# An attention block with one V projection ahead of the first scores and one order for units 0 and 1

## What was changed

On TensorE, projection 16 moves from behind the first scores to in front of them. Projections 22 and 23 move from behind the third scores (`scores(2)`) to between the two pairs of turnings of unit 1, where unit 0 has projections 20 and 21. On ScalarE, in unit 1 the copy of turning 0 now comes ahead of the exponentials of unit 2 and the evacuation of projections 22 and 23; the copy of turning 2 stays behind them. VectorE's program is unchanged, and so is the amount of work.

```diff
@@ tensor engine @@
                             project(i)
                             if i in parts:
                                 second_pe(pe, v, parts[i])
+                        project(EARLY)
                         scores(0)
-                        for i in range(EARLY, EARLY + 4):
+                        for i in range(EARLY + 1, EARLY + 4):
                             project(i)
                         scores(1)
                         for u in range(NH):
                             if u and u + 1 < NH:
                                 scores(u + 1)
-                                if u == 1:
-                                    project(EARLY + 6)
-                                    project(EARLY + 7)
                             turn(u, 0)
                             turn(u, 1)
-                            if u == 0:
-                                project(EARLY + 4)
-                                project(EARLY + 5)
+                            if u < 2:
+                                project(EARLY + 4 + 2 * u)
+                                project(EARLY + 5 + 2 * u)
                             if u >= 2:
                                 values(u - 2)
                             turn(u, 2)
@@ scalar engine @@
                         for i in range(EARLY + 1, EARLY + 4):
                             evacuate(i)
                         for u in range(NH):
-                            if u + 1 < NH and u != 0:
+                            if 2 <= u < NH - 1:
                                 exps(u + 1)
-                                if u == 1:
-                                    evacuate(EARLY + 6)
-                                    evacuate(EARLY + 7)
                             i, q = u // 2, u % 2
                             for m in (0, 2):
-                                if u == 0 and m == 2:
-                                    exps(1)
-                                    evacuate(EARLY + 4)
-                                    evacuate(EARLY + 5)
+                                if u < 2 and m == 2:
+                                    exps(u + 1)
+                                    evacuate(EARLY + 4 + 2 * u)
+                                    evacuate(EARLY + 5 + 2 * u)
                                 act.wait_ge(p_tp, TT * u + m + 1)
```

## What the kernel has to compute

```python
Q = (x @ Wq.T).reshape(b, n, H, R)      # H = 8 heads, R = 64
K = (x @ Wk.T).reshape(b, n, H, R)
V = (x @ Wv.T).reshape(b, n, H, d)      # d = 256
attn = jnp.einsum('bnhr,bmhr->bhnm', Q, K)
attn = jax.nn.softmax(attn, axis=-1)
out = jnp.einsum('bhnm,bmhd->bnd', attn, V)
```

## Where the time went without the edit

| what | us |
|---|---|
| median of 3 runs | 4081.73 (4080.09 to 4091.97) |
| the profiled execution, its own time | 4086.61 |
| its span | 4084.9 |
| TensorE busy | 3392.4 (83%) |
| VectorE busy | 2431.3 (60%) |
| ScalarE busy | 1473.6 (36%) |
| mean granted TensorE clock | 0.922 of full |

### Profiler output for the unedited kernel

How to read it: one execution, slowest core, us unless ns; L and a number is a source line. 1 busy time by engine, 2 the same in 40 slices (tenths; PEclk the granted TensorE clock), 3 DMA queues, 4 the chain that set the end, 5 groups by cost and what they waited for, 6 DMA issues and landing times. The chain is left out here.

```text
span 4084.9 us, 36479 instructions
## 1 busy us (share of the span) xinstructions
PE 3392.4 (83%) x10444; PEld 1698.0 (42%) x10445; DVE 2431.3 (60%) x3024; ACT 1473.6 (36%) x2742; POOL 616.1 (15%) x753
## 2 busy tenths in 40 slices
PE   4778787878787876679969999999999999977991
PEld 1233333333333332246634444444444444436771
DVE  4599999999999999722214253434343434443335
ACT  1535354545444443123314232323323232323440
POOL 0000101010101010223300010110101010106771
PEclk9899898988998898789979999999999999988996
DMA  2122222222222222332220000010101010125447
GB/s 77 48 72 82 73 81 74 81 76 86 70 85 69 85 65 76 108 141 66 66 94 17 24 28 25 26 40 11 48 8 46 5 46 5 46 125 168 152 148 274
DMA packets 160949, 297.59 MB, mean 73 GB/s; under 512 B 27618, under 2 KB 84578, under 8 KB 159586
## 3 DMA queue, kind: packets, MB, share of 16 engines
q1 hardware_dynamic: 136914, 236.09, 18.1%
q0 software_dynamic: 20352, 57.17, 3.8%
q10 hardware_dynamic: 3600, 3.35, 0.2%
HBM read 202.37 MB, written 94.16 MB: 73 GB/s over the span
## 5 line engine op out<-in xcount | busy, mean ns | idle before, releaser
L1135 PE MATMUL ps<-hs,ident 128*128 128x512 f32 x1024 | 563.6, 702 | 231.2 <-DVE hs L1243 231.1
L1237 DVE TENSOR_TENSOR_SCAN hs<-dA,hs 128x2048 f32<-128x2048 f32 x128 | 565.5, 4418 | 7.4 <-DVE hs L1229 0.9
L394 POOL COPY rows<-new_slot 128x64 f32<-128x64 f32 x48 | 34.1, 739 | 2974.5 <-DVE new_pl L520 2962.1
L1135 PEld LDWEIGHTS ps<-hs,ident 128*128 128x128 f32 x1024 | 224.0, 225 | 558.0 <-issue 280.6
L1821 PE MATMUL ps<-pT,V 128*128 128x512 f32 x1024 | 449.3, 593 | 7.0 <-DVE pT L1929 7.0
L1193 ACT ACTIVATE dA<-dl,w_An 128x511 f32<-128x511 f32 x512 | 326.1, 709 | 339.9 <-DVE hs L1237 338.2
L1229 DVE TENSOR_TENSOR hs<-u,bb 128x2048 f32<-128x2048 f32 x128 | 292.5, 2285 | 12.5 <-PE ps L1135 11.5
L1243 DVE TENSOR_TENSOR hs<-hs,cb 128x2048 f32<-128x2048 f32 x128 | 290.1, 2267 | 0.0
L1821 PEld LDWEIGHTS ps<-pT,V 128*128 128x128 f32 x1024 | 190.2, 190 | 226.8 <-issue 218.1
L1366 POOL DMA_INDIRECT slots<-og,idt x232 | 241.8, 1042 | 273.7 <-DVE og L1454 197.6
L1872 ACT ACTIVATE pp<-ps,nm 128x512 f32<-128x512 f32 x256 | 172.3, 685 | 221.7 <-DVE nm L1913 211.9
(11 more groups left out here) (288 smaller groups left out, 5076.6 us busy)
## 6 DMA issues: line engine op xcount, KB each, us to landing
bb<-bcd SPq DMA_DIRECT2D x128, 256.0 KB, 3.4
cb<-bcd SPq DMA_DIRECT2D x128, 256.0 KB
xg<-sorted SPq DMA_DIRECT2D x232, 136.0 KB, 2.1
slots<-zeros SPq DMA_DIRECT2D x136, 128.0 KB, 1.8
mb<-modd SPq DMA_DIRECT2D x64, 256.0 KB, 4.1
qrg<-slots SPq DMA_DIRECT2D x16, 1024.0 KB, 8.0
rg<-slots SPq DMA_DIRECT2D x36, 256.0 KB, 3.5
w_Lr<-in_Lora SPq DMA_DIRECT2D x9, 576.0 KB, 3.7
```

The costliest lines, as they stand in the source:

```text
L1135: ins = pe.matmul(ps[:, j, :], ident[:, :], m.hs[:, N % 3, j, :], start=False, stop=(N % NS == NS - 1))
L1237: dve.tensor_tensor_scan(state, m.dA[:, N % 2].rearrange("p j t -> p (j t)"), state, 0.0, ALU.mult, ALU.add).then_inc(s_h, 1)
```

## A guess before measuring

TensorE was taken to bound the kernel where the change acts. Per block 4.4 + 0.5 - 0.4 = 4.5 us, times eight 36 us faster, gave 4046 us, range 4038 to 4060 us; faster 0.94, same 0.04, slower 0.02.

## Measured

New time over old: 0.9927, so faster.

The kernel with the change took 4056.9 us (median of 5 runs, 4046.68 to 4060.99) against 4083.0 us before (5 runs, 4080.09 to 4091.97). The ratio is 0.9927, 95% interval [0.9917, 0.9938], which is 30 us faster (25 to 34) over all runs; the two medians are 26 us apart. The profiled execution took 4060.99 us, 25.6 us less than the one before (4086.61 us). Its span was 4059.2 us and its mean granted clock 0.928.

A forecast was written before the change was run, and what follows sets the result against it.

The forecast's parts named there:

- the 2.8 us wait in unit 1: Attention blocks, before unit 1's late turnings: TensorE waits for a ScalarE copy; the new order removes 2.8 us a block.
- less 0.4 us: Per-block deduction; the text explains up to 0.3 us, returning as a wait at the third scores or first values.
- 90% or more busy: Second half of the kernel: TensorE is 90% or more busy and bounds it where the change acts.
- The lower clock after the wait: Unit 1, eight transposes and eight score matmuls: they ran slow after the wait; 1.6 us more a block to win.
- The early projection: Before the first scores: a projection fills the 0.69 us wait, but first scores start 1.1 us later; gain about 0.5 us.
- a chain of exponentials without slack: Attention blocks, all units: late exponentials keep TensorE in short waits at low clock, 5.5 us more a block; slower 0.02.
- Its 4090 us: Kernel time if the slackless chain holds: 5.5 us more per block and the 4.5 us lost; slower 0.02.

## Afterwards

### Why the prediction was nearly right, and where it was off

- **Which wait, and who makes it.** The prediction held that TensorE bounds the attention blocks and that the 2.8 us wait in unit 1 is not VectorE's, which the profile's list of waits names, but that of a ScalarE copy queued behind four exponentials and two evacuations. This was right, and it is the main cause of the outcome: without that wait and the slow work behind it the eight blocks are 31.5 us shorter. With the new order of unit 1 alone (projection 16 left behind the first scores) the kernel took 4046.86 instead of 4083.88 us, 37 us less. Each attention block was shorter by 3.8 to 4.0 us, and the other 5.5 us lie outside the blocks. The prediction's terms for a block were 2.8 us of wait and 1.6 us of work at the lower clock, less 0.4 us, of which its own text gives a reason for up to 0.3 us. Both halves of the order are needed: with ScalarE's order alone the wait fell from 2.8 to 0.34 us and the kernel was 18 us faster (4065.68 us), no more, since the exponentials then wait for turnings that stand behind the projections and the next scores waited 1.42 us for them; with TensorE's order alone it was unchanged (ratio 1.0, interval 0.9991 to 1.001), since the copy still stood behind the exponentials. One reading was loose: TensorE is 90% or more busy in the slices of the attention blocks, not in the whole second half, where four slices show 6, 7, 7 and 1.
- **The lower clock after the wait.** The prediction counted 1.6 us a block for work that ran slow after the wait. After the change the eight transposes took 1.04 instead of 1.94 us and the eight score matmuls 1.99 instead of 2.70 us. The mean granted clock over unit 1 of one block rose from 0.82 to 1.00 of full, where full is 2.4 GHz and the low level is half of it. Right for these eight blocks, though the price hangs on more than the wait: in a kernel with the early projection alone three of the eight blocks ran on at full clock after the same 2.8 us (late turnings at 1.06 us for eight). What decides it was not tested.
- **The early projection.** The prediction gave the projection in front of the first scores 0.5 us in each of eight blocks, 4 us in all. This step failed: with that projection alone the kernel was no faster (4084.83 against 4083.88 us, ratio 1.0005, interval 0.9995 to 1.0014). The step took only TensorE and ScalarE into account and was right for block 0 alone, which was 0.61 us shorter with the projection early than without it (101.35 against 101.96 us, both with the new unit 1). In the seven other blocks it made the block 0.84 us longer (102.80 against 101.96 us). The first scores start 1 us later, so the normalising of unit 0 on VectorE starts 1.2 us later (8.81 instead of 7.63 us after ScalarE's table load; 8.59 in block 0), and there it meets a GpSimd copy of 1.05 us (128x1024 f32, the rows of the next mixture). In the kernel before, the copy ran just behind it: in the seventh block the normalising ended at 3345.44 us and the copy began at 3345.88 us. One normalising instruction took 1.71 instead of 0.48 us, and TensorE waited 1.2 us for it, in seven blocks. (The missing 0.2 us came ahead of that: the small negation of the maxima took 0.39 instead of 0.17 us beside a GpSimd indirect DMA issue.) With the early projection kept and the GpSimd copies moved to a moment without normalising, 0.2 us or less of the wait was left, the seven blocks took 101.5 us, and the kernel took 4042.5 us, 41 us faster than before instead of 30. Against the blocks with the new unit 1 alone that is 3.8 us less in all, near the 4 us that were forecast for the early projection. So it is the meeting, and not the later start as such. What the prediction sized at +4 us of gain was 0.6 - 7 x 0.84 = -5.3 us inside the blocks.
- **What VectorE and GpSimd do to each other** is told in the Trainium skill, "SBUF — State Buffer", section "Who interferes with whom": the two share a second pair of ports, a `tensor_scalar` that runs in a two-port mode takes it for its whole length, and whoever issues second waits in full. The trace agrees that one of the two waits for about the other's length: the four instructions grew by 1.27 us in all (2.95 against 1.68 us), and the copy kept its 1.05 us. It does not bear out the order: by the starts on record the long VectorE instruction began 0.37 us ahead of the copy, and it was the one that waited. It began during an indirect DMA issue that ended as the copy began. Such an issue alone made the negation 0.22 us longer, and 0.22 + 1.05 = 1.27 us; that the instruction waited for the issue first and then for the copy is an estimate from these numbers and was not tested.
- **Time outside the blocks.** The prediction counted none, and in the profiled pair none is left over: 4.2 us went away between the blocks, with the granted clock at 0.98 instead of 0.94 in one such stretch for the same work, and 4.8 us were added behind the last one (453.5 against 448.7 us). That the change made either is not shown. In the kernel with TensorE's order alone, whose time was the same as before, the profiled execution also had 4.9 us less between the blocks; with the new unit 1 alone it was 6.7 us, with the copies moved 12.6 us. Behind the last block the other kernels, whose program is the same there, took 449.5 to 453.2 us, and ahead of the first one the executions differ by up to 7.6 us. What decides where TensorE falls to the lower clock there was not tested.
- **The sum.** Predicted 36 us faster, 4046 us; measured 4056.9 us, 26 us less by the medians and 30 us by the ratio over all runs (25 to 34). Inside the blocks 26.2 us instead of 36: 31.5 us from unit 1 where 32 were predicted, and 5.3 us lost by the early projection where 4 were to be won. So 9.3 us of the 11 us between 4046 and 4056.9 us are the early projection; that the time still lay within the stated 4038 to 4060 us says nothing for that step. The way that was named to the other side, a chain of exponentials without slack, was there only as waits of 0.2 to 0.3 us at full clock. Its 4090 us sets 5.5 us more a block against the 4.5 us won; with the 4.5 us lost as well, as its text says, the sum would be some 4126 us.
- **What stays open.** Where the 5.5 us outside the blocks come from with the new unit 1 alone, and why one wait of TensorE is followed by the lower clock and another of the same length is not.

### What to carry to other kernels

When a wait of the bounding engine is made by the order on another one, change both orders in one step and do not judge by one half (here they gave 18 us and nothing alone, 37 us together): the copy that frees a buffer goes ahead of long work, and the bounding engine's filler goes into the time that the long work takes. Before moving a stage by a microsecond, look at what GpSimd does just ahead of and just behind the VectorE work that moves with it; a change that reads as free on TensorE and ScalarE can push VectorE into a GpSimd copy. Where a program runs the same block many times, compare a block that lacks one of the engines' work with the others; here the first block, the only one without GpSimd copies, pointed at the cause.

### What the runs showed of the hardware that had not been expected

- A VectorE `tensor_scalar` of 128x512 f32 from SBUF to SBUF took 0.48 us (median of 256), and 1.69 to 1.71 us where a GpSimd copy of 1.05 us began before it had ended. The GpSimd copy was no longer for it.
- Beside GpSimd's indirect DMA issues the effect is weaker and goes both ways: with the copies moved, one issue beside the same normalising took 1.23 instead of 0.96 us, and the four normalising instructions 1.87 instead of 1.68 us.
- The price of an idle wait of TensorE is not fixed by its length. In the kernel before, a wait of 2.8 us was followed by the low clock in all eight blocks. With the early projection alone the same wait was followed by full clock in blocks 1 to 3 and by half clock in the others. Its block 1 and then its block 6, the late turnings and the fourth scores:

```profile
2386.31 1.06 PE L1809 MATMUL ps<-ident,pp 128*128 128x128 f32 x8 [2.80 <-DVE pp L1922]
2387.30 1.99 PE L1796 MATMUL ps<-Kt,Q 64*128 64x512 f32 x8
...
3355.11 1.94 PE L1809 MATMUL ps<-ident,pp 128*128 128x128 f32 x8 [2.81 <-DVE pp L1922]
3356.98 3.79 PE L1796 MATMUL ps<-Kt,Q 64*128 64x512 f32 x8
```

  The windows of 8 us around the two give the granted clock behind the busy times, 1.00 and 0.57:

```profile
2385.40:2393.40 8.00, 7.09 (x32) 4.00 (x33) 4.97 (x8) 2.90 (x8) 0.00 (x0) 1.00 0.00 0
3354.20:3362.20 8.00, 7.09 (x25) 4.15 (x26) 3.31 (x6) 1.36 (x3) 0.00 (x0) 0.57 0.00 0
```

  So the same wait cost 2.8 us in one block and 5.5 us in the other. The shorter wait of 1.2 us in unit 0 was followed by full clock in all seven blocks of the kernel after.
